# Graph layers on one core: the row split moved from the updates into the walks' first turn, run rows kept in SBUF, top-2 taken per group, and the own product added by an identity product

**Trace summary.** How to read it: one execution, slowest core, us unless ns; L and a number is a source line. 1 busy time by engine, 2 the same in 40 slices (tenths; PEclk the granted TensorE clock), 3 DMA queues, 4 the chain that set the end, 5 groups by cost and what they waited for, 6 DMA issues and landing times. The chain is left out here.

```text
span 3032.6 us, 49702 instructions
## 1 busy us (share of the span) xinstructions
PE 2239.2 (74%) x14804; PEld 1788.6 (59%) x14805; DVE 1919.9 (63%) x3992; ACT 539.1 (18%) x1381; POOL 1867.8 (62%) x1927
## 2 busy tenths in 40 slices
PE   5547777556996557477675999999659999977484
PEld 3224455346995334355454888888448888866374
DVE  4546666453123666666664887887688878857534
ACT  3002111132233631011113000000320000005121
POOL 1777777633552057777774777777447777762374
PEclk8776888757998678788887999999879999987687
DMA  6676666635535256666664666666346666652246
GB/s 213 215 227 219 213 216 214 195 89 159 161 117 170 103 185 230 221 224 218 216 217 133 205 223 218 222 219 219 114 136 229 219 218 215 216 183 71 87 130 203
DMA packets 261538, 567.19 MB, mean 187 GB/s; under 512 B 55902, under 2 KB 122246, under 8 KB 261446
## 3 DMA queue, kind: packets, MB, share of 16 engines
q0 software_dynamic: 91248, 249.03, 29.3%
q1 hardware_dynamic: 166918, 313.81, 28.4%
q10 hardware_dynamic: 3280, 3.28, 0.3%
HBM read 301.79 MB, written 264.15 MB: 187 GB/s over the span
## 5 line engine op out<-in xcount | busy, mean ns | idle before, releaser
L855 DVE SCALAR_TENSOR_TENSOR walk_state<-walk_state,walk_mark,walk_ring 128x256 f32<-128x256 f32 x1552 | 750.6, 484 | 411.0 <-DMA walk_ring<-support,walk_idx 157.0
L679 PE MATMUL bank<-graph_parts,walk_pick_hot 128*128 128x256 bf16 x8400 | 960.3, 275 | 10.9 <-DVE walk_pick_hot L656 10.9
L679 PEld LDWEIGHTS bank<-graph_parts,walk_pick_hot 128*128 128x128 bf16 x8400 | 823.9, 99 | 131.7 <-DVE walk_pick_hot L656 11.3
L817 POOL DMA_INDIRECT walk_ring<-a,walk_idx x736 | 716.7, 974 | 286.8 <-issue 151.4
L817 POOL DMA_INDIRECT walk_ring<-h,walk_idx x400 | 393.1, 983 | 245.1 <-DVE walk_state L867 118.3
L817 POOL DMA_INDIRECT walk_ring<-support,walk_idx x416 | 406.7, 978 | 187.6 <-issue 93.8
L656 DVE TENSOR_TENSOR walk_pick_hot<-bank,walk_node 128x3200 bf16<-128x3200 f32 x116 | 404.0, 3483 | 2.7 <-PE bank L664 2.7
L2028 DVE TENSOR_TENSOR experts_result<-bank,experts_down_b 128x256 f32<-128x256 f32 x120 | 50.9, 424 | 287.3 <-PE bank L1975 287.3
L1955 PE MATMUL bank<-experts_cols,experts_up_w 128*128 128x128 f32 x1472 | 192.7, 283 | 25.9 <-SPq L1915 15.3
L1955 PEld LDWEIGHTS bank<-experts_cols,experts_up_w 128*128 128x128 f32 x1472 | 181.7, 199 | 28.7 <-issue 25.7
L1975 PE MATMUL bank<-experts_down_w,experts_hidden 128*128 128x256 f32 x736 | 182.8, 386 | 0.0
(11 more groups left out here) (436 smaller groups left out, 2861.8 us busy)
## 6 DMA issues: line engine op xcount, KB each, us to landing
state<-walk_state SPq DMA_DIRECT2D x256, 512.0 KB
state<-walk_state SPq DMA_DIRECT2D x128, 384.0 KB
state<-walk_state SPq DMA_DIRECT2D x128, 256.0 KB
walk_mix_cols<-z_cols SPq DMA_DIRECT2D x20, 640.0 KB
walk_ring<-a,walk_idx POOLq DMA_INDIRECT x736, 3.3
experts_up_w<-in_L_ffn_w SPq DMA_DIRECT2D x18, 512.0 KB, 8.4
experts_down_w<-in_L_ffn_w SPq DMA_DIRECT2D x18, 512.0 KB, 5.2
walk_ring<-support,walk_idx POOLq DMA_INDIRECT x416, 2.9
```

Source lines behind the costliest of these rows:

```text
L679: last = pe.matmul(self.picked_bank(s), self.hot[:, s, t, :], self.parts[:, t, part, :], start=(t == 0 and part == 0), stop=(t == NT - 1 a ...
L817: pool.indirect_dma_start(ring[:, j, :], None, table[:, :], bass.IndirectOffsetOnAxis(idx[:, h, j:j + 1], 0)).then_inc(arrived[j], 16)
L855: vec.scalar_tensor_tensor(out=state[:, j, :], in0=state[:, (j - 1) % RING, :], scalar=mark[:, h, j:j + 1], in1=row, op0=join, op1=merge). ...
```

**Timings so far.**

| what | value |
|---|---|
| time, median of 3 | 3035.01 us (3034.68 to 3039.14) |
| profiled execution, its own time | 3034.3 us |
| span | 3032.6 us |
| PE, PEld, DVE, ACT, POOL busy | 74%, 59%, 63%, 18%, 62% |
| end of walk 1: last fetch of the run row, to update 1's first DMA | 1603.1 to 1610.3 us |
| update 1 (first DMA to walk 2's first DMA) | 1610.3 to 1659.5 us |
| walk 2 (to update 2's first DMA) | 1659.5 to 2149.1 us |
| update 2 (to walk 3's first DMA) | 2149.1 to 2225.1 us |
| PE's four instructions (L2679) of one tile's product in update 2 | 1.03 us |
| one step of a walk on VectorE (L855), mean | 484 ns |
| update 3 (to the route's first VectorE pass) | 2715.6 to 2805.2 us |

**Task.**

```python
h1 = relu(x @ Wp1.T + bp1)
p1 = segment_max(h1[src], dst)
x = relu(concat([x, p1]) @ Wm1.T + bm1)             # update 1
p2 = segment_max(x[src], dst)                       # walk 2
y2 = relu(concat([x, p2]) @ Wm2.T + bm2)            # update 2
x = layernorm(y2 + x, ln2_g, ln2_b)
p3 = segment_max(x[src], dst)                       # walk 3
y3 = relu(concat([x, p3]) @ Wm3.T + bm3)            # update 3
x = layernorm(y3 + x, ln3_g, ln3_b)
```

**Patch.**

- SplitRows is no longer called in updates 1 and 2. Its five `rest` and five `low` passes on VectorE stand behind steps 0 to 10 (without 4) of the first turn of walks 2 and 3. That turn gathers all 26 rows and picks none, and stands ahead of the groups of turns instead of behind them. The last group's turns are written out behind the loop.
- In the last turn, compares and diagonals that prepare a turn to come are left out. Behind the steps of its second half VectorE gathers a lane's run row into `late` if it lies in the last 13 steps; other run rows are fetched from DRAM before the last stores.
- The top-8 and its indices are found per group of tiles in `Scores.take`, in the update and in layer 0's convolution, instead of at the start of the route. The products use 2 PSUM banks, the scores 2.
- Update 1 stores its last group tile by tile.
- In updates 2 and 3 PE adds the own half by a product with the identity, and VectorE takes maximum and residual from PSUM in one pass a tile, in place of an addition a tile and a pass a group.

```diff
+        self.late_at = self.sb("late_at", [P, RING])
...
+SPLIT_AT = (0, 1, 2, 3, 5, 6, 7, 8, 9, 10)
...
+                vec.tensor_scalar(c.late_at[:, :], step_no[:, LANE - RING:LANE], f[:, 1:2], None, ALU.is_equal)
+                step(vec.tensor_scalar(f[:, 4:5], f[:, 1:2], float(LANE - RING), None, ALU.is_lt))
                 step(vec.tensor_tensor(f[:, 1:2], f[:, 1:2], f[:, 0:1], ALU.add))
-                step(vec.tensor_copy(c.run_idx[:, :], f[:, 1:2]))
+                step(vec.tensor_scalar(f[:, 5:6], f[:, 1:2], -float(EP), None, ALU.add))
+                step(vec.tensor_tensor(f[:, 5:6], f[:, 5:6], f[:, 4:5], ALU.mult))
+                step(vec.tensor_scalar(f[:, 5:6], f[:, 5:6], float(EP), None, ALU.add))
+                step(vec.tensor_copy(c.run_idx[:, :], f[:, 5:6]))
...
-    def beside(self, vec, i, n):
+    def beside(self, vec, i, n, last):
+        opening = isinstance(i, int) and i < 0
         for s, at in enumerate(self.steps):
-            if n == (at + 3) % TURN:
-                self.compare(vec, i * self.K + (s + (self.K if at + 3 < TURN else 0)), s)
-            if n == at - 4:
+            next_turn = at + 3 < TURN
+            if n == (at + 3) % TURN and not (last and next_turn) and not (opening and not next_turn):
+                self.compare(vec, i * self.K + (s + (self.K if next_turn else 0)), s)
+            if n == at - 4 and not last:
                 self.diagonal(vec, i * self.K + (s + self.K), s)
...
+    def piece(self, vec, n):
+        if n in SPLIT_AT:
+            part, g = list(self.in_order())[SPLIT_AT.index(n)]
+            part(vec, g)
...
+            if plain:
+                gather_turn(0, range(TURN))
+            with pool.Fori(plain, TURNS) as i:
+                gather_turn(i, gathered)
+            if reduce != "sum":
+                for q in range(len(PARTS)):
+                    pool.wait_ge(stored[q], 16 + 16 * (TURNS * 2 - 1))
+                pool.indirect_dma_start(run[:, :], None, dram["state"][:, :],
+                                        bass.IndirectOffsetOnAxis(c.run_idx[:, 0:1], 0)).then_inc(run_in, 16)
...
-                pool.indirect_dma_start(run[:, :], None, dram["state"][:, :],
-                                        bass.IndirectOffsetOnAxis(c.run_idx[:, 0:1], 0)).then_inc(run_in, 16)
...
+            def late_row(j):
+                vec.wait_ge(walked, LANE - RING + (j + 1 + CREDIT))
+                if j == 0:
+                    vec.tensor_scalar(late[:, :], state[:, 0, :], c.late_at[:, 0:1], None, ALU.mult
+                                      ).then_inc(late_step, 1)
+                else:
+                    vec.wait_ge(late_step, j)
+                    vec.scalar_tensor_tensor(out=late[:, :], in0=state[:, j, :], scalar=c.late_at[:, j:j + 1],
+                                             in1=late[:, :], op0=ALU.mult, op1=ALU.add).then_inc(late_step, 1)
...
+                            picks.beside(vec, i - plain, n, last)
                         piece(n)
-                    vec.wait_ge(walked, i * TURN + ((h + 1) * RING + CREDIT))
-                    stage(i + 1, h)
-                    vec.wait_ge(idx_ready, i * 2 + (h + 3))
+                        if last and h == 1 and j > 0 and reduce != "sum":
+                            late_row(j - 1)
+                    if not last:
+                        vec.wait_ge(walked, i * TURN + ((h + 1) * RING + CREDIT))
+                        stage(i + 1, h)
...
+            def between(i, w):
+                def piece(n):
+                    w.between(vec, n)
+                    if plain:
+                        split.piece(vec, n)
+                walk_turn(i, piece, range(TURN) if plain else gathered)
...
+                vec.tensor_tensor(run[:, :], run[:, :], late[:, :], ALU.add).then_inc(late_step, 1)
...
-UPDATE_BANKS = (2, 3, 7)
+UPDATE_BANKS = (2, 3)
+SCORE_BANKS = (6, 7)
...
+    def take(self, vec, g):
+        r, tiles = self.r, rows_of(g)
+        step = Chain(vec, self.top_step, 2 * g)
+        scores = self.bank(g)[:, 0:J * self.X].rearrange("p (t e) -> p t e", t=J)
+        vec.wait_ge(self.gated, g * J + J)
+        if self.gate_bias is None:
+            last = vec.tensor_copy(r.logits[:, tiles, :], scores)
+        else:
+            last = vec.tensor_tensor(r.logits[:, tiles, :], scores,
+                                     self.gate_bias[:, :].unsqueeze(1).to_broadcast([P, J, self.X]), ALU.add)
+        last.then_inc(self.taken, 1)
+        vec.wait_ge(self.taken, g + 1)
+        for t in tiles_of(g):
+            last = vec.max(r.top[:, t, :], r.logits[:, t, :])
+        step(last)
+        for t in tiles_of(g):
+            last = vec.max_index(r.top_i[:, t, :], r.top[:, t, :], r.logits[:, t, :])
...
-            for t in range(NT):
-                last = vec.max(top[:, t, :], r.logits[:, t, :])
-            step(last)
-            for t in range(NT):
-                last = vec.max_index(top_i[:, t, :], top[:, t, :], r.logits[:, t, :])
...
+    LAST_DIFFERS = True
...
-    def multiply(self, pe, t):
+    def multiply(self, pe, t, addend=None):
         pe.wait_ge(self.cols_ready, t + 1)
         if t >= len(UPDATE_BANKS):
             pe.wait_ge(self.added, t - len(UPDATE_BANKS) + 1)
         for k in range(KD):
             last = pe.matmul(self.bank(t), self.cols[:, t % 4, k, :], self.w[:, k, :], start=(k == 0),
-                             stop=(k == KD - 1))
+                             stop=(k == KD - 1 and addend is None))
+        if addend is not None:
+            last = pe.matmul(self.bank(t), self.c.ident[:, :], addend, start=False, stop=True)
         last.then_inc(self.product, 1)
...
-        if parts is not None:
-            split = SplitRows(c, name, layer.rows, parts, sb("left", [P, 2, J, D]))
...
+                else:
+                    for t in tiles_of(g):
+                        sp.wait_ge(done, t + 1)
+                        sp.dma_start(tile_rows(out_rows, t), layer.rows[:, t, :]).then_inc(saved, 16)
...
-                        product.multiply(pe, ahead[j - 1])
+                        product.multiply(pe, ahead[j - 1], layer.own[:, ahead[j - 1], :] if ln else None)
...
-                    if parts is not None:
-                        if j == (4 if ln else 3) and within(k - HIGH_AFTER):
-                            act.wait_ge(done, k if ln else k * J + J)
-                            split.high(act, k - HIGH_AFTER)
-                        if j == (2 if ln else 1) and within(k - MID_AFTER):
-                            split.mid(act, k - MID_AFTER)
...
-                vec.tensor_tensor(y[:, t, :], product.bank(t), layer.own[:, t, :], ALU.add
-                                  ).then_inc(product.added, 1)
-            def residual_of(g):
-                vec.wait_ge(product.added, g * J + J)
-                vec.scalar_tensor_tensor(out=y[:, rows_of(g), :], in0=y[:, rows_of(g), :], scalar=0.0,
-                                         in1=layer.rows[:, rows_of(g), :], op0=ALU.max, op1=ALU.add
-                                         ).then_inc(residual, 1)
...
-                if parts is not None and not ln and within(k):
-                    split.rest(vec, k)
-                if parts is not None and ln and within(k - 2):
-                    split.low(vec, k - 2)
+                if last and within(k - 4):
...
+                    scores.take(vec, k - 4)
+            if last:
+                for g in (G - 2, G - 1):
+                    scores.take(vec, g)
...
-                update(c, "update1", layer, d["w_m1_t"], out_rows=d["a1"], parts=parts)
+                update(c, "update1", layer, d["w_m1_t"], out_rows=d["a1"])
                 layer.own = Local(c, inner, "graph1")("own", [P, NT, D])
                 edge_walk(c, "walk2", d["a1"], "max0", (Own(c, "own2", layer, d["w_m2_t"], d["L1_gnn_bm2"]),),
-                          parts=parts, pattern=THREE_PICKS)
+                          parts=parts, pattern=THREE_PICKS, split_rows=layer.rows, split_left=layer.own)
```

More of the change, by code:

```diff
@@ L718, in all_scalar, with in_order, all_vector @@
                 self.mid(act, g - 1)
-    def all_vector(self, vec):
+    def in_order(self):
         for g in range(G + 1):
             if g < G:
-                self.rest(vec, g)
+                yield self.rest, g
             if g > 0:
-                self.low(vec, g - 1)
+                yield self.low, g - 1
+    def all_vector(self, vec):
+        for part, g in self.in_order():
+            part(vec, g)
         vec.wait_ge(self.low_ready, G)
+    def piece(self, vec, n):
+        if n in SPLIT_AT:
+            part, g = list(self.in_order())[SPLIT_AT.index(n)]
+            part(vec, g)
     def low(self, vec, g):
@@ L769, in edge_walk @@
             steps, banks = pattern
-            picks = RowPicks(c, sb, name, parts, steps, [c.bank[b][:, 0:D] for b in banks], c.bank[7][:, 0:P])
```

(52 more changed lines are left out.)

91 lines of the change are left out of this document (56 added, 35 removed).

**After the run.** Change in run time: -0.77%.

The changed kernel takes 3011.32 us (median of 4, 3008.44 to 3014.04) where the kernel before, timed beside it, takes 3034.85. The ratio is 0.9923, with a 95% interval of 0.9905 to 0.9941. That is 23.5 us less, where 37 were forecast.

A forecast was written before the change was run, and what follows sets the result against it. GpSimd's gather issue was to bound walks 2 and 3, VectorE updates 2 and 3, gathers and the split's tail update 1. Terms -8 -16 -2 -7 -9.5 -4 +7.5 +2 gave -37 us: 2998 us, range 2981 to 3015.

The forecast's parts named there:

- Update 1, forecast 8 us shorter: Update 1: its last sum ends at 1650.3 us but it closes at 1659.5 on the split's tail; 8 us off.
- Update 2, forecast 16 us shorter: Update 2: VectorE loses three 1.49 us passes a group, 22 us, gains 1.6; less waits on PE, 16 us off.
- The term that failed is PE's: Update 2: part of VectorE's saving becomes waits on PE, whose tile grows by half of 1.03 us.
- the third pass: Update 2: the residual pass leaves VectorE, about 1.49 us a group over five groups.
- strongest way to the other side: Split blocks VectorE, gathers and picks about 15 us a walk; update 2 becomes PE-bound; ends near 3042 us; slower 0.02.
- Update 3 and the two routes, forecast 9 us shorter: Update 3 loses the 7.5 us residual but takes in top-2 work, 2 us off; top search before both routes, 7 off.
- The first turns of walks 2 and 3, forecast 9.5 us longer together: Turn 0: three more gathers at about 1.25 us each, 7.5 us in two walks; ten split passes, 2 us stall.
- Walk ends, forecast 13.5 us shorter with the last turns: Closing writes no longer wait 3.4 us for the run row, 9.5 us in three walks; last turns 4 us off.
- The other 4.6, forecast 4: Last turns of walks 2 and 3: drop 3.48 us compares, gain 13 passes of 0.48 us; 2 us off each.

**Why the prediction was right in direction and too large.**

The range, 2981 to 3015 us, held the measured 3011.32, near its upper end. The kernel got faster by 23.5 us, not 37. Two terms of the sum, 11 us together, account for most of the miss, and inside one of them two errors partly cancel, which was luck.

**The main cause** of the gain is that the split of the rows into bf16 parts left updates 1 and 2. With the split alone put back there, and all else as changed, the kernel took 3025.17 us, a ratio of 0.9982 to the kernel before against 0.9923, and the two intervals do not meet, so the move is worth about 0.6% or 18 us. By the stages of one profile it was 15: 10.3 off update 1 and 13.9 off update 2, and 9.0 on walks 2 and 3. All the rest of the change together, without the move, is worth 0.2%, some 6 us: part of what it gains at the walk ends and in the routes goes back in update 2, which with the split in it took 3.4 us more than before the change, and in update 1 (1.1 us).

**Update 1, forecast 8 us shorter, was 9.2 shorter.** The step was right: the gathers set the pace and the split's tail stood behind them. With the split back, and the last group still stored tile by tile, the update took 50.3 us, so it is not the stores.

**Update 2, forecast 16 us shorter, was 10.5 shorter. This is the first failing step.** The prediction called VectorE the limit, counted three passes of 1.49 us that leave it in each group of five tiles (two of the split, one of the residual), 22 us in all, and took off 6 us for its longer sums and for waits on PE. The limit was rightly read: before the change VectorE was busy for 11.5 of the 11.8 us of a middle group. The two split passes did leave a limiting engine. With them gone and the residual still on VectorE, a middle group took 8.9 us, VectorE busy for 8.7, and the whole update 64.8, so that these two passes gave 11.2 us of the 14.9 counted for them. The term that failed is PE's. The identity products that pay for the residual pass raise PE's busy time in a group from 6.4 to 8.35 us, while VectorE falls to 7.3, and the group takes 9.1: VectorE's missing 1.49 us turn up as a wait of 1.6 us for PE. So the third pass, 7.5 us of the 22, bought nothing, and the update took 65.5 us. That is, in part, what the prediction gave as its strongest way to the other side, PE's extra product making update 2 bound by PE. It was not the two PSUM banks: with three a group took 8.85 us, 0.24 less. That PE sets the pace is read from its busy and waiting time, which add up to the group, and from the first group, which grew from 7.6 to 8.85 us with the identity product though VectorE had less to do; no run shortened PE's product by itself.

**Update 3 and the two routes, forecast 9 us shorter, were 7.5 shorter** (3.1 in layer 0, 4.4 in layer 1). The top search of the first groups now runs under the update, and only that of the last stays behind it; no run undid this part alone, so its share is argued. In update 3 the identity product does save in the middle groups, 11.9 us to 10.9 and 11.0, since VectorE stays the limit there (10.5 of 10.9). It loses most of that at the start, where 20.5 us pass to the first root in place of 17.8 and the first group takes 8.8 in place of 7.7: update 3 with its route took 124.5 us with it and 125.2 without. So the identity product, the last part of the title, is worth nothing that these runs can measure.

**The first turns of walks 2 and 3, forecast 9.5 us longer together, were 14.7 longer. This is the second failing step.** The 9.5 us were 7.5 for three more gathers a walk and 2 of stall for the ten split passes. Neither size is right. With 26 gathers and no split passes the turns took 32.6 and 33.2 us, where those of 23 gathers had taken 31.8 and 32.4 before: 1.7 us more, not 7.5, because before the change three gathers of such a turn had waited for steps of the walk, 2.3 and 2.8 us a turn. The split passes then cost 13.0 us, not 2. They did not hold up the ring of 13 rows, and no wait stood between gathers; it is the gathers themselves that got longer. Twenty-one of them in the two turns lie beside a split pass and take 1.10 to 2.26 us, most of them 1.49 or more, in place of 0.95: a gather that begins while such a pass runs stands until the pass is over and ends 0.82 us behind it. With the same passes at the same place but one operand read from PSUM, the gathers were back at 0.95 us and the first turns at 33.3 and 33.1 us, from 40.1 and 38.7. So it is the SBUF operands, not the time on VectorE. The Trainium skill states that there is such a contention: "Shares its SBUF interfaces with VectorE — contention with DVE instructions in a 2-port perf mode or with two SBUF inputs" (GPSIMD Engine Reference, 8. Key points). The trace agrees for two SBUF inputs, and prices it at 0.54 us for most of the gathers and at up to 1.3, a figure that the page does not give. The sign of it was there before the change: in updates 1 and 2 gathers of 1.7 to 2.1 us stood beside such passes, among others of 0.95.

**Walk ends, forecast 13.5 us shorter with the last turns, were 13.0 shorter in three walks** (14.1 to 7.8 us from last gather to closing write in walk 2, 12.7 to 9.0 in walk 3, 11.3 to 8.3 in walk 1). With the run row fetched after the last stores again these stretches grew by 8.4 us in all, where 9.5 were forecast. The other 4.6, forecast 4, lie in walks 2 and 3 alone, the ones whose last turn no longer makes compares; no run put those back. The step was right.

The rest, some 2 us longer over the stages that the change did not mean to touch, is of the size by which those stages vary from run to run.

**The strongest way to the other side** had a second half, that the split in the first turns would cost 15 us a walk. Put back in the updates it freed 5.2 and 3.8 us a walk: it costs through the gathers and not through VectorE's queue.

**What to carry to other kernels.**

Read which engine is the limit from one period in the middle of a stage, not from the stage's average. In update 2 before the change VectorE was busy for 58 of 76 us over the stage and for 11.5 of 11.8 in a middle group. And when work goes from that engine to another, add it up there: 1.4 us of busy time a group left VectorE and 1.9 came to PE. PE then had 8.35 us of work a group, and with its waits the group took 9.1 us, as against 8.9 when VectorE had been the limit with 8.7. The same exchange paid in the middle groups of update 3, where VectorE stayed ahead.

When work of VectorE is moved under GpSimd's gathers, look at the kind of its operands as well as its length. A gather that begins under a long pass with both inputs in SBUF waits for its end; under passes that read PSUM it does not. And moving work from a stage that waits for it to one that has idle time pays even at a loss there: 24 us off the updates for 9 on the walks.

**What the runs showed of the hardware.**

- GpSimd's indirect DMA of 128 rows takes 0.95 us to issue. If a VectorE pass of 1,280 float32 a partition with both tensor inputs in SBUF is running when it begins, it ends 0.81 to 0.83 us after the end of that pass, whatever was left of it: 20 times of 20 in the first turns of the changed kernel, with issues of 1.10 to 2.26 us. A pass that begins 0.17 to 0.29 us after the issue does not lengthen it (0.94 to 0.95 us, four times in update 1 before the change). Where the two begin together, within 0.03 us, the issue took 0.95 us and the pass 1.52 in place of 1.49 (update 2 before the change, 2170.14 us).
- With one input in PSUM the pass takes the same 1.48 us and the issue stays at 0.95. The walk's own compare, 3.48 us with one input in PSUM, is the second witness: 94 gathers of walk 2 lie under it in the changed kernel, and their mean is 0.95 us, the longest 0.98.
- Beside the walk's own steps, 256 elements with both inputs in SBUF, and nothing else, the mean of 88 gathers of walk 2 is 1.00 us.
- PE's identity product in float32 (two instructions a tile) takes 0.59 us from first start to last end at a granted clock of 1.00. It overlaps the product ahead of it, and PE's busy time in a group of five tiles grows by 1.9 us, 0.39 a tile.
